# Expert rows scattered back to their tokens with the residual added in sorted order, and the weight fold ahead of the first experts

## Chip, cores and metric

The kernel runs on one core of a Trainium2 chip. The metric is the device time of one execution in microseconds (us); a kernel's time is the median of its runs. Engines are named as in the profile: PE (TensorE), DVE (VectorE), ACT (ScalarE), POOL (GpSimd) and SP (SyncE, which here only issues transfers).

## The reference

Three layers over x of 4 x 1024 tokens of 256 numbers, all float32:

```python
x = x + 0.5 * ffn(layernorm(x))     # first pass, "f1"
x = x + attention(layernorm(x))     # 8 heads of 64, keys and values from a latent of 64
x = x + 0.5 * ffn(layernorm(x))     # second pass, "f2", the same weights

def ffn(h):                          # 8 experts, each token goes to one
    logits = h @ gate_w.T
    rw = sigmoid(max(logits)); e = argmax(logits)
    xs = h * rw                      # the router's weight scales the input
    return ((xs @ w_up[e].T) * silu(xs @ w_gate[e].T)) @ w_down[e].T   # inner width 128
```

## The kernel before

**Tokens and slots.** The 4096 tokens are 32 tiles of 128 rows, held in SBUF as `x_res` for the whole run. For the experts the rows are sorted: each expert gets whole tiles, so that there are 40 tiles of 128 slots (`SLOT_TILES`), some of whose slots are empty.

**An expert pass** ("f1" and "f2") goes through these steps:

1. DVE takes statistics of the rows (L285), norms them, PE turns them and computes the logits. DVE finds each token's expert (`dve_route`, L337 to 413). PE adds up ranks (`pe_ranks`, L457 to 459). DVE makes one-hot tables of each token's slot: `hot_hi` (which of 40 tiles), `hot_lo` (which of 128 rows, L399), and `hot_id`, which is `hot_hi` times the token's tile number (DVE, L404) and times its row number (ACT, `act_hot_id`, L451). PE multiplies `hot_lo` by `hot_id` over the 32 tiles (`pe_tokens`, L444, 80 columns). DVE turns the result into `token_of`, the list of the token in each slot (L413).
2. At the same time ACT norms all rows and scales them by the sigmoid (`act_scaled_rows`, L476), and SP stores them to DRAM as `scaled_x`, two tiles at a time (`sp_scaled_rows`, L492).
3. POOL gathers one slot tile after another from `scaled_x` by `token_of` with an indirect DMA (`pool_sorted_rows`, L509), four tiles ahead of PE at most: it waits until PE has turned the tile that holds the buffer.
4. The expert loop of 40 tiles is written as a pipeline. For each tile, PE turns the rows (L544), multiplies by gate and up (L560), turns the hidden rows (L569) and multiplies by down (L576). DVE copies the turned rows out of PSUM (L635, L641) and multiplies the gate by up (L647). ACT applies silu (L613), copies the result out of PSUM (`y_out`, L606) and issues its store to `sorted_y` in DRAM, in sorted order (L619).
5. After all 40 stores POOL gathers the results back into token order, one token tile at a time, by `slots` (`pool_gather`, L675), and DVE adds half of them to `x_res` (`dve_gathered`, L683); in the first pass it takes the statistics for the attention from the sum at once. In the second pass SP stores each finished tile to `out` (L1370).

**Between the passes.** Behind the first experts PE folds the attention's weights: eight small groups of matmuls (L1453 to 1464), each of which waits for ACT to copy the last one out of its bank (L1426 to 1435). Then come four batches of attention. Each begins with a loop that finds, for each query, the maximum over its keys (PE L720, DVE L726); the prologue of the first batch also works through the rows that come back from the gather: QT = 8 tiles first, and the others in odd places of the loop of maxima. In each batch PE multiplies queries and keys (L913, L916), ACT takes the exponential (L1120), PE multiplies by the values (L928) and by `w_vo` (L1061), and DVE adds the result to `x_res` (L1293). In the last batch the first layers of the second pass's routing run beside the attention, and ACT loads the experts' weights anew, since their place is used by the attention.

**Order.** Each engine runs one program, written out by hand (the blocks at the end of the file); engines wait on semaphores. In the blocks, POOL issues `pool_sorted_rows`, `pool_gather`, the attention's work, and then the first two again. SP's queue (L1360 to 1372) holds the loads, the stores of the scaled rows, the attention's, the scaled rows again, and the output. PE runs transposes, ranks, tokens, experts, fold, attention, and then the same four steps for "f2".

## Time and profile before

| | |
|---|---|
| median of 3 runs | 1233.26 us (1230.51 to 1238.82) |
| the profiled execution | 1230.36 us, of which its span holds 1228.5 |
| busy, share of the span | PE 1015.6 us (83%), DVE 793.1 (65%), POOL 676.8 (55%), ACT 488.7 (40%) |
| chain that ended last | PE 60%, DVE 10%, "issue" 9%, ACT 8%, POOL 7%, DMA 3% |

The span runs from the first to the last recorded instruction of one execution. Stages in it: routing of the first pass to 82 us, its experts to 153, the way back, the fold and the prologue to 236, the attention to 1034, routing of the second pass to 1088, its experts to 1162, the way back and the output to the end. In a timeline, a row is: start and duration in us, engine (with q for its queue of issued instructions), line, operation, destination and sources with their sizes, how many instructions the row joins, and in brackets the idle time before them and what ended it. In the windows, a clock of 1.00 is 2.4 GHz for TensorE and 0.50 is 1.2 GHz; that column says 1.00 in the first 88 us too, where the durations of the matmuls are those of 1.2 GHz.

### The profile page before, as it was taken

To read this page: it belongs to the slowest core of one execution; us is meant where nothing else is said; L and a number is where in the kernel's file an instruction comes from. 1 tells how busy PE (TensorE), PEld (TensorE's weight loads), DVE (VectorE), ACT (ScalarE), POOL (GpSimd) and SP (SyncE) were. 2 spreads that over 40 slices of the span, in tenths; PEclk is the share of its full clock that TensorE was granted. 3 is DMA by queue.
4 is the path that set the end of the run, shared out by engine and by line. 5 is a ranking of instruction groups with operands and counts; after the bars stand their busy time and mean duration, and the time that the engine had idled before them with its cause. 6 is when DMAs were issued, how large, how long until landed. Compare 5 with 4: busy or idle time off the path is not lost.

```text
span 1228.5 us, 17831 instructions
## 1 busy us (share of the span) xinstructions
PE 1015.6 (83%) x5480; PEld 586.7 (48%) x5481; DVE 793.1 (65%) x1211; ACT 488.7 (40%) x760; POOL 676.8 (55%) x385
## 2 busy tenths in 40 slices
PE   5849974599999989999998999998999999559700
PEld 5838842244444544444454444445455555448600
DVE  6565557667878747787873877877667744555431
ACT  1353430344444434444434444442455554344300
POOL 0025353277677537677644677773677785035371
PEclk9999967699999989999998999999999999669955
DMA  8045522000000100000010000001002000145453
GB/s 286 11 162 155 146 76 91 20 2 1 1 1 1 44 2 1 1 1 1 1 44 2 1 1 1 1 1 44 1 1 99 6 1 1 48 145 163 128 147 122
DMA packets 39484, 60.26 MB, mean 49 GB/s; under 512 B 5872, under 2 KB 33008, under 8 KB 38384
## 3 DMA queue, kind: packets, MB, share of 16 engines
q1 hardware_dynamic: 19424, 25.30, 5.8%
q0 software_dynamic: 6912, 18.88, 5.8%
q10 hardware_dynamic: 13072, 15.09, 3.5%
q8 instruction: 45, 0.74, 0.3%
q14 instruction: 31, 0.25, 0.1%
HBM read 30.81 MB, written 23.07 MB: 44 GB/s over the span
## 4 chain that ended last, share of the span: by engine, by line
PE 60%; DVE 10%; issue 9%; ACT 8%; POOL 7%; DMA 3%; DVEq 1%; ACTq 0%; POOLq 0%; SPq 0%
PE ps_o L928 14%; PE ps L913 9%; PE ps L560 6%; PE ps L720 5%; ACT arena_b L1120 5%; POOL arena_b L1322 5%; PE ps_x L700 4%; DVE maxes L726 3%; PE ps L916 3%; PE ps L1061 3%; PE ps L197 2%; PE ps_x L949 2%; ACT rows_store L476 2%; POOL arena_b L675 2%; PE ps L544 2%
## 5 line engine op out<-in xcount | busy, mean ns | idle before, releaser
L1322 POOL TENSOR_TENSOR arena_b<-arena_b 128x1024 f32<-128x1024 f32 x224 | 537.2, 2398 | 275.0 <-PE ps_o L928 168.3
L726 DVE TENSOR_REDUCE maxes<-ps 128x2 f32<-128x1024 f32 x256 | 311.8, 1218 | 183.5 <-PE ps L720 180.5
L1120 ACT ACTIVATE arena_b<-ps 128x1024 f32<-128x1024 f32 x256 | 255.7, 1024 | 190.6 <-PE ps L916 178.2
L928 PE MATMUL ps_o<-arena_b,latent_now 128*64 128x512 f32 x1024 | 261.6, 617 | 14.1 <-ACT arena_b L1120 5.1
L913 PE MATMUL ps<-q_split,keys_now 64*128 64x512 f32 x1536 | 223.7, 396 | 0.0
L509 POOL DMA_INDIRECT arena_b<-scaled_x,token_of x80 | 75.7, 947 | 179.8 <-issue 81.2
L913 PEld LDWEIGHTS ps<-q_split,keys_now 64*128 64x128 f32 x1536 | 147.6, 189 | 30.0 <-issue 2.4
L928 PEld LDWEIGHTS ps_o<-arena_b,latent_now 128*64 128x64 f32 x1024 | 53.0, 135 | 150.0 <-ACT arena_b L1120 133.1
L1239 DVE RECIPROCAL rows_store<-rows_store 128x256 f32<-128x256 f32 (+1 forms) x72 | 112.6, 1565 | 12.0 <-ACT rows_store L1131 12.0
L916 PE MATMUL ps<-q_shift 64*128 64x512 f32 x512 | 102.0, 393 | 0.0
L675 POOL DMA_INDIRECT arena_b<-sorted_y,slots x64 | 60.7, 948 | 65.7 <-DMA sorted_y<-arena_b 26.9
L720 PE MATMUL ps<-keys_now,q_split 64*128 64x512 f32 x384 | 88.1, 454 | 3.1 <-DVE maxes L726 2.1
L560 PE MATMUL ps<-arena_a,arena_b 128*128 x320 | 86.7, 395 | 0.8 <-issue 0.8
L720 PEld LDWEIGHTS ps<-keys_now,q_split 64*128 64x128 f32 x384 | 36.6, 187 | 68.1 <-issue 47.2
L1061 PE MATMUL ps<-w_vo,arena_b 128*128 128x256 f32 x256 | 59.4, 386 | 7.6 <-DVE x_res L1293 5.0
L647 DVE TENSOR_TENSOR arena_b<-arena_b,ps 128x128 f32<-128x128 f32 x80 | 23.1, 288 | 57.9 <-issue 37.5
L560 PEld LDWEIGHTS ps<-arena_a,arena_b 128*128 128x128 f32 x320 | 56.7, 198 | 7.5 <-issue 2.0
L1061 PEld LDWEIGHTS ps<-w_vo,arena_b 128*128 128x128 f32 x256 | 47.4, 190 | 23.1 <-DVE arena_b L1246 11.5
L720 PE MATMUL ps<-keys_next,q_split 64*128 64x512 f32 x128 | 34.0, 527 | 27.1 <-DVE maxes L726 25.7
L613 ACT ACTIVATE arena_b<-ps 128x128 f32<-128x128 f32 x80 | 22.2, 277 | 84.2 <-PE ps L560 75.6
L700 PE MATMUL ps_x<-arena_a,w_qk 128*128 (+1 forms) x112 | 55.6, 619 | 0.0
L683 DVE SCALAR_TENSOR_TENSOR x_res<-arena_b,x_res 128x256 f32<-128x256 f32 (+1 forms) x64 | 27.0, 422 | 43.7 <-DMA arena_b<-sorted_y,slots 38.4
(175 smaller groups left out, 1125.6 us busy)
## 6 DMA issues: line engine op xcount, KB each, us to landing
sorted_y<-arena_b ACTq DMA_DIRECT2D x80, 128.0 KB
scaled_x<-rows_store SPq DMA_DIRECT2D x32, 256.0 KB, 2.1
x_res<-x_in SPq DMA_DIRECT2D x4, 1024.0 KB, 13.4
keys_now<-keys_next SPq DMA_DIRECT2D x4, 1024.0 KB, 4.7
out<-x_res SPq DMA_DIRECT2D x32, 128.0 KB
arena_a<-w_gu SPq DMA_DIRECT2D x1, 2048.0 KB, 15.8
arena_a<-w_gu ACTq DMA_DIRECT2D x1, 2048.0 KB, 7.7
arena_b<-scaled_x,token_of POOLq DMA_INDIRECT x80
```

The source lines that it names most:

```text
L560: last = nc.tensor.matmul(banks[2 + k % 2][:, 0:2 * INNER], rows_t[:, k % 2, c * P:(c + 1) * P], gu_rows[:, ds(e * (DC * 2 * INNER) + c * ...
L675: pool.indirect_dma_start(rows_back[:, k, :], None, sorted_y[:, :], bass.IndirectOffsetOnAxis(ap=slots[:, t:t + 1], axis=0)) \
L700: last = nc.tensor.matmul(bank, w_qk[:, d, slot, :], xn_t[:, d, ds(tokens, HALF)], start=(d == 0), stop=(d == DC - 1))
L720: last = nc.tensor.matmul(ps_m[a], q_hi[h, slot, qt * P:(qt + 1) * P], keys[h, k_hi, half * HALF:(half + 1) * HALF], start=True, stop=True)
L726: nc.vector.tensor_reduce(maxes[:, 2 * m:2 * m + 2], ps[2][:, :, :], AX_X, ALU.max) \
L913: nc.tensor.matmul(ps_s[n % 2][:, a, :], keys_now[h, key, k], query[h, p, q], start=(key == k_hi and query is q_hi), stop=False)
L916: last = nc.tensor.matmul(ps_s[n % 2][:, a, :], shift_ones[h, :], shift_row[h, q], start=False, stop=True)
L928: last = nc.tensor.matmul(ps_o[h, :], latent_now[:, kt, :], src, start=(kt == 0), stop=(kt == KT - 1))
L1061: last = nc.tensor.matmul(ps_m[t % 2][:, 0:D], att_o[:, p, t * P:(t + 1) * P], w_vo[:, p, :], start=(p == 0), stop=(p == PAIRS - 1))
L1120: nc.scalar.activation(dst, ps_s[n % 2][:, :, :], ACT.Exp, scale=SCALE).then_inc(sem("exp_done"), 1)
L1239: nc.vector.reciprocal(inv, inv).then_inc(sem("inverted"), 1)
L1322: nc.gpsimd.tensor_tensor(t, t, probs[kt % PROBS].rearrange("p a n -> p (a n)"), ALU.add) \
```

## The change

**Rows.** POOL now gathers the raw rows (from the input in the first pass, from the DRAM buffer `x_late` in the second) instead of normed and scaled ones, with eight buffers (`HELD`) instead of four. `act_scaled_rows` and `sp_scaled_rows` go, and with them `scaled_x`. The layernorm moves into the weights and the scale: subtracting a row's mean is multiplying by a constant matrix, so PE multiplies the gate and up weights of all experts by that `centre` matrix once (`pe_centre`, copied back by ACT), in the first pass ahead of the experts; SP stores the centred weights for the second pass, and ACT loads those instead of the raw ones. What is left is one factor for each row, the inverse deviation times the sigmoid. It is brought into sorted order by one more product like that for the list: DVE splits it in three bf16 parts, makes `hot_scale`, PE multiplies (`pe_slot_scales`) and DVE adds the parts (`scale_of`). It is applied in the silu (ACT) and in the gate's product (DVE).

**Residual and way back.** DVE adds half of the expert's result to the gathered row while it is still in sorted order (`add_rows`, into `y_rows`). POOL then scatters the 128 rows of a finished slot tile to their tokens' places with an indirect DMA, to `x_mid` in the first pass and to the output in the second. Empty slots get an index past the end (`token_to`) and are left out by the bounds check. `sorted_y`, the gathers back, the additions in token order and SP's stores of the output go. In the first pass SP loads `x_mid` back into `x_res`, eight loads of four tiles, and DVE takes the statistics from these. SP stores `x_res` to `x_late` behind each batch's attention; POOL's second list of gathers waits for all of these.

**Engines.** In the expert loop ACT takes over the two copies out of PSUM from DVE, and DVE takes the result from ACT. POOL's order is: eight gathers, then for each tile its scatter and the gather of the tile eight further on. The memsets for the shift rows move to the start of POOL's program, into an own buffer. The product for the list is 120 columns wide instead of 80, since it also marks the empty slots.

**Fold.** The fold of the attention's weights moves from behind the first experts to the place between the ranks and the product for the list, on PE and on ACT (`act_hot_id` of the first pass comes behind it).

```diff
+HELD = 2 * RING
...
-FOLD_O = (7, 4)
+FOLD_O = (7, 2)
...
+            scale, rest = st[:, 4, :], st[:, 5, :]
+            dve.wait_ge(sem(f"scale_{tag}"), 1)
+            link(nc.vector.tensor_copy(scale_part[:, 0, :], scale))
+            link(nc.vector.tensor_tensor(rest, scale, scale_part[:, 0, :], ALU.subtract))
+            link(nc.vector.tensor_copy(scale_part[:, 1, :], rest))
+            link(nc.vector.tensor_tensor(rest, rest, scale_part[:, 1, :], ALU.subtract))
+            link(nc.vector.tensor_copy(scale_part[:, 2, :], rest))
+            for j in range(PARTS):
+                nc.vector.tensor_tensor(hot_scale[:, :, j, :], hot_hi,
+                                        scale_part[:, j, :].unsqueeze(2).to_broadcast(highs), ALU.mult) \
+                    .then_inc(sem(f"hot_scale_{tag}"), 1)
             dve.wait_ge(sem(f"tokens_{tag}"), 1)
-            parts = banks[5][:, 0:2 * SLOT_TILES].rearrange("p (a h) -> p a h", a=2)
+            parts = banks[5][:, 0:3 * SLOT_TILES].rearrange("p (a h) -> p a h", a=3)
...
+            link(nc.vector.scalar_tensor_tensor(in_tile, parts[:, 2, :], spare[:, 0:1], ids, ALU.mult, ALU.add))
+            nc.vector.tensor_scalar(token_to[:, :], in_tile, spare[:, 0:1], None, ALU.subtract) \
+                .then_inc(sem(f"token_to_{tag}"), 1)
...
+        def dve_slot_scales(dve, tag):
+            dve.wait_ge(sem(f"slot_scales_{tag}"), 1)
+            parts = banks[4][:, 0:PARTS * SLOT_TILES].rearrange("p (a h) -> p h a", a=PARTS)
+            nc.vector.tensor_reduce(scale_of[:, :], parts, AX_X, ALU.add).then_inc(sem(f"scale_of_{tag}"), 1)
...
+        def pe_slot_scales(pe, tag):
+            pe.wait_ge(sem(f"hot_scale_{tag}"), PARTS)
+            for t in range(NT):
+                last = nc.tensor.matmul(banks[4][:, 0:PARTS * SLOT_TILES], hot_lo[:, t, :],
+                                        hot_scale[:, t, :, :].rearrange("p a h -> p (a h)"),
+                                        start=(t == 0), stop=(t == NT - 1))
+            last.then_inc(sem(f"slot_scales_{tag}"), 1)
+        def pe_centre(pe, experts):
+            for e in experts:
+                if e >= 2:
+                    pe.wait_ge(sem("centred"), e - 1)
+                for c in range(DC):
+                    for d in range(DC):
+                        last = nc.tensor.matmul(banks[6 + e % 2][:, c * 2 * INNER:(c + 1) * 2 * INNER],
+                                                centre[:, int(c != d), :], gu_sb[:, e, d, :],
+                                                start=(d == 0), stop=(d == DC - 1))
+                last.then_inc(sem("centre_made"), 1)
+        def act_centre(act, experts):
+            for e in experts:
+                act.wait_ge(sem("centre_made"), e + 1)
+                nc.scalar.activation(gu_sb[:, e, :, :], banks[6 + e % 2].rearrange("p (c n) -> p c n", c=DC), ACT.Copy) \
+                    .then_inc(sem("centred"), 1)
...
+        def pool_rows(pool, tag, source, target):
+            def gather(t):
+                pool.indirect_dma_start(rows_in[:, t % HELD, :], None, source,
+                                        bass.IndirectOffsetOnAxis(ap=token_of[:, t:t + 1], axis=0)) \
+                    .then_inc(sem(f"in{t % HELD}_{tag}"), 16)
+            def scatter(t):
+                pool.wait_ge(sem(f"y_ready_{tag}"), t + 1)
+                pool.indirect_dma_start(target, bass.IndirectOffsetOnAxis(ap=token_to[:, t:t + 1], axis=0),
+                                        y_rows[:, t % RING, :], None, bounds_check=target.shape[0] - 1,
+                                        oob_is_err=False).then_inc(sem(f"y_stored{t % RING}_{tag}"), 16)
             pool.wait_ge(sem(f"token_of_{tag}"), 1)
+            for t in range(HELD):
+                gather(t)
+            pool.wait_ge(sem(f"token_to_{tag}"), 1)
             for t in range(SLOT_TILES):
...
+                scatter(t)
+                if t + HELD < SLOT_TILES:
+                    gather(t + HELD)
...
             def tile(t, k, ahead):
                 if in_range(t):
                     silu(t, k)
+                if in_range(t + 2):
+                    copy_in(t + 2, (k + 2) % HELD)
+                if in_range(t - 1):
+                    copy_hidden(t - 1, (k - 1) % HELD)
...
+                nc.vector.scalar_tensor_tensor(hid[:, k % 2, :], banks[2 + k % 2][:, INNER:2 * INNER],
+                                               scale_of[:, ds(t, 1)], silu_g[:, k % 2, :], ALU.mult, ALU.mult) \
+                    .then_inc(sem(f"hid_{tag}"), 1)
+            def add_rows(t, k):
+                dve.wait_ge(sem(f"down_{tag}"), t + 1)
+                if old(t, RING):
+                    r = k % RING
+                    dve.wait_ge(sem(f"y_stored{r}_{tag}"), 16 * (t // RING) if isinstance(t, int) else (t - r) * 4)
+                nc.vector.scalar_tensor_tensor(y_rows[:, k % RING, :], banks[6 + k % 2][:, 0:D], 0.5, rows_in[:, k, :],
+                                               ALU.mult, ALU.add).then_inc(sem(f"y_ready_{tag}"), 1)
...
+        def sp_mid_loads(sp):
+            for k in range(RING):
+                sp.wait_ge(sem(f"y_stored{k}_f1"), 16 * (SLOT_TILES // RING))
+            for g in range(MID_LOADS):
+                n = NT // MID_LOADS
+                sp.dma_start(x_res[:, g * n * D:(g + 1) * n * D].rearrange("p (t d) -> p t d", d=D),
+                             mid_tiles[:, g * n:(g + 1) * n, :]).then_inc(sem(f"mid_loaded{g}"), 16)
...
         def act_attention(act):
             act_std(act, "att", 0, QT)
+            act.wait_ge(sem("centred_stored"), 16)
...
-                        act.dma_start(gu_sb, w_gu).then_inc(sem("experts_loaded_f2"), 16)
+                        act.dma_start(gu_rows, w_centred).then_inc(sem("experts_loaded_f2"), 16)
...
+            def arrived(t):
+                n = NT // MID_LOADS
+                if t % n == 0:
+                    dve.wait_ge(sem(f"mid_loaded{t // n}"), 16)
+                tile_stats(t, "att")
...
+            def late_rows(t0, n, added):
+                sp.wait_ge(sem("att_added"), added)
+                sp.dma_start(late_tiles[:, ds(t0, n), :],
+                             x_res[:, ds(t0 * D, n * D)].rearrange("p (t d) -> p t d", d=D)) \
+                    .then_inc(sem("late_stored"), 16)
...
+                t0 = sp.snap(b * QT)
+                late_rows(t0, QT, QT * b + QT)
             pairs(BATCH - 1, True)
+            for t in range(NT - QT, NT, 2):
+                late_rows(t, 2, t + 2)
...
-            sp_scaled_rows(sp, "f1")
+            sp.wait_ge(sem("centred"), EXPERTS)
+            sp.wait_ge(sem("y_ready_f1"), RING)
+            sp.dma_start(w_centred, gu_rows).then_inc(sem("centred_stored"), 16)
+            sp_mid_loads(sp)
             sp_attention(sp)
-            sp_scaled_rows(sp, "f2")
-            with sp.Fori(0, NT) as t:
-                col = sp.snap(t * D)
-                sp.wait_ge(sem("ffn_added_f2"), t + 1)
-                sp.dma_start(out_tiles[:, ds(t, 1), :], x_res[:, ds(col, D)].unsqueeze(1)) \
-                    .then_inc(sem("out_stored"), 16)
-            sp.wait_ge(sem("out_stored"), 16 * NT)
+            for k in range(RING):
+                sp.wait_ge(sem(f"y_stored{k}_f2"), 16 * (SLOT_TILES // RING))
...
-            pool_sorted_rows(pool, "f1")
-            pool_gather(pool, "f1")
+            pool_fill_shift(pool)
+            pool_rows(pool, "f1", x_rows, x_mid)
             pool_attention(pool)
-            pool.wait_ge(sem("valued"), STEP_B * BATCH)
-            pool_sorted_rows(pool, "f2")
-            pool_gather(pool, "f2")
+            pool.wait_ge(sem("late_stored"), 16 * (BATCH - 1 + QT // 2))
+            pool_rows(pool, "f2", x_late, out_rows)
...
                 dve_tile_experts(dve, tag, ends)
+                dve_slot_scales(dve, tag)
                 dve_experts(dve, tag)
                 if tag == "f1":
                     dve_attention(dve)
-                else:
-                    dve_gather(dve)
...
-            act_scaled_rows(act, "f1")
-            act_experts(act, "f1")
             for p in range(PAIRS):
...
+            act_hot_id(act, "f1")
+            act_centre(act, range(EXPERTS))
+            act_experts(act, "f1")
...
-            pe_tokens(pe, "f1")
-            pe_experts(pe, "f1")
-            pe.wait_ge(sem("y_ready_f1"), SLOT_TILES)
             pe.wait_ge(sem("raw_loaded"), 64)
...
             pe.wait_ge(sem("fold_copied"), 4 * PAIRS)
+            pe_tokens(pe, "f1")
+            pe_slot_scales(pe, "f1")
+            pe.wait_ge(sem("experts_loaded_f1"), 32)
+            pe.wait_ge(sem("centre_ready"), 2)
+            pe_centre(pe, range(EXPERTS))
+            pe_experts(pe, "f1")
+            pe.wait_ge(sem("y_ready_f1"), SLOT_TILES)
             pe_attention(pe)
             pe_transposed(pe, "f2")
             pe_ranks(pe, "f2")
             pe_tokens(pe, "f2")
+            pe_slot_scales(pe, "f2")
```

## Rows read from the trace of the kernel before

**Rows 1.** Windows by stage: PE, PEld, DVE, ACT, POOL busy, clock, DMA, GB/s.

```profile
153.00:236.00 83.00, 44.34 (x135) 21.48 (x135) 56.80 (x126) 17.53 (x37) 31.73 (x36) 0.63 0.23 70
...
236.00:1034.00 798.00, 759.04 (x4257) 382.26 (x4257) 560.80 (x522) 362.78 (x463) 536.29 (x224) 0.99 0.03 10
...
1091.00:1162.00 71.00, 68.69 (x360) 57.87 (x360) 35.91 (x120) 26.36 (x80) 35.69 (x38) 0.97 0.49 143
...
1162.00:1228.50 66.50, 0.00 (x0) 0.00 (x0) 13.60 (x32) 0.00 (x0) 30.43 (x32) 0.52 0.43 130
```

**Rows 2.** Timeline of POOL, first experts: start, us, what [idle before <- releaser].

```profile
78.58 1.10 POOL L509 DMA_INDIRECT arena_b<-scaled_x,token_of  x1 [76.05 <-issue]
...
79.98 0.94 POOL L509 DMA_INDIRECT arena_b<-scaled_x,token_of  x1 [0.30 <-issue]
...
139.62 0.94 POOL L509 DMA_INDIRECT arena_b<-scaled_x,token_of  x1 [0.68 <-PE ps L544]
```

**Rows 3.** Timeline of PE, ACT and DVE, the first pass's lists.

```profile
58.39 1.06 PE L459 MATMUL ps<-arena_a,ones 128*128 128x256 f32 x2
...
69.96 1.35 ACT L451 ACTIVATE hot_id<-hot_hi,my_p 128x1280 bf16<-128x1280 bf16 x1
...
70.20 1.48 DVE L404 TENSOR_TENSOR hot_id<-hot_hi,count_p 128x1280 bf16<-128x1280 bf16 x1
...
71.61 3.49 DVE L399 TENSOR_TENSOR hot_lo<-st,count_p 128x1024 bf16<-128x1024 f32 x3
...
71.75 0.72 PE L444 MATMUL ps<-hot_id,hot_lo 128*128 128x80 bf16 x8 [12.29 <-DVE hot_id L404]
...
76.37 0.18 DVE L413 CAST token_of<-arena_a 128x40 int32<-128x40 f32 x1
```

**Rows 4.** Timeline of PE: gate and up, the fold, the projection.

```profile
83.85 2.07 PE L560 MATMUL ps<-arena_a,arena_b 128*128 x4 [0.41 <-issue]
...
139.29 1.03 PE L560 MATMUL ps<-arena_a,arena_b 128*128 x4
...
162.00 1.11 PE L1459 MATMUL ps<-arena_b 64*128 64x64 f32 x4
...
164.08 1.11 PE L1459 MATMUL ps_o<-arena_b 64*128 64x64 f32 x4
...
1031.96 3.72 PE L1061 MATMUL ps<-w_vo,arena_b 128*128 128x256 f32 x16
```

**Rows 5.** Timeline of five engines: first and last steps of the expert stages.

```profile
81.62 0.66 PE L544 MATMUL ps<-ident,arena_b 128*128 128x128 f32 x2 [5.75 <-DMA arena_b<-scaled_x,token_of]
...
147.09 0.38 PE L544 MATMUL ps<-ident,arena_b 128*128 128x128 f32 x2
...
152.53 0.82 ACTq L619 DMA_DIRECT2D sorted_y<-arena_b  x2
...
1085.63 0.18 DVE L413 CAST token_of<-arena_a 128x40 int32<-128x40 f32 x1
...
1088.28 0.96 POOL L509 DMA_INDIRECT arena_b<-scaled_x,token_of  x1 [53.37 <-DMA scaled_x<-rows_store]
...
1099.61 0.38 ACT L606 ACTIVATE arena_b<-ps_o 128x256 f32<-128x256 f32 x1
```

**Rows 6.** Timeline of DVE and SP: statistics of loaded rows, the last stores.

```profile
6.75 3.90 DVE L285 BATCH_NORM_STATS2 stats<-x_res  x8 [6.75 <-DMA x_res<-x_in]
...
167.46 0.43 DVE L285 BATCH_NORM_STATS2 stats<-x_res 128x6 f32<-128x256 f32 x1
...
1167.81 58.98 SPq L1370 DMA_DIRECT2D out<-x_res  x32
```

**Rows 7.** Windows and timeline of PE in the loop of maxima.

```profile
196.00:198.00 2.00, 0.50 (x2) 1.00 0.24 66
...
198.00:200.00 2.00, 0.79 (x2) 0.56 0.23 66
...
216.96 0.79 PE L720 MATMUL ps<-keys_next,q_split 64*128 64x512 f32 x2 [1.32 <-DVE maxes L726]
```

212 lines of the change are left out of this document (75 added, 137 removed).

## The prediction

> **What bounds the kernel now.** I read the windows by stage first [rows 1]. The attention (236 to 1034) keeps PE at 759 of 798 us, and the change leaves its loops alone, so everything lies in the two expert passes and what hangs on them. In the second expert stage (1091 to 1162) PE is busy for 68.7 of 71 us and POOL for half of it. In the 83 us after the first stage PE is at 44 and POOL at 32 us, and in the last 66.5 us PE does nothing: POOL gathers rows back and SP stores them.
>
> Then the timeline of POOL [rows 2]: gathers that wait for nothing start 1.25 us apart (0.95 us and a gap of 0.30). Inside the expert stage a gather comes only each 1.62 us (0.94 and 0.68 of waiting for PE). So PE's four steps for a tile set the pace, 1.62 us, and POOL has 0.37 us to spare.
>
> **The change part by part: the expert loop.** One gather for each of 40 tiles becomes a gather and a scatter, both POOL instructions, in one order: scatter t, gather t+8. No row shows a scatter. From below I take the 0.41 us that ACT needs to issue a store of the same 128 KB (0.82 for two) [rows 5]; from above the 1.84 us per store of SP's last 32 (58.98/32) [rows 6]. It is nearest to the gather, being the same instruction on the same engine with the same 128 rows, so I take 1.25 with its gap. A tile then costs POOL 2.50 us, against PE's 1.62: **POOL becomes the bound**. The ends are 0.71 + 1.25 = 1.96 and 1.84 + 1.25 = 3.09 us a tile. Queued behind each scatter are the next gather and so PE's turn of that tile; eight tiles held cover it, since a landing takes 3.0 us (gather at 78.58, PE's turn at 81.62) [rows 2, 5]. ACT and DVE swap copies and additions: each has two or three operations a tile, like the 0.38 us that ACT took for a tile's result [rows 5], under the 2.50.
>
> **First pass, ahead of the experts.** The fold of the weights moves from behind the experts to 59.45, where PE has finished the ranks (58.39 + 1.06) [rows 3]. PE is at 1.2 GHz there: still at 83.85 the gate-up group takes 2.07 us, and 1.03 at 139.29 [rows 4]. The fold's eight steps then cost 2.08 us each (162.00 to 164.08), 16.6 us, to 76.1. That overfills PE's gap of 12.29 us, which ended at 71.75; behind it wait ACT's hot_id (1.35 us) and PE's token matmuls [rows 3]. Those are 120 columns wide instead of 80: 4 x 0.72 becomes 2.9 to 4.3, I take 3.5, so they end at 81.4 (76.1 + 0.4 + 1.35 + 3.5). DVE is behind as well: from the end of hot_lo at 75.10 five small operations (about 0.2 each, as the 0.18 of L413) and three products like L404's 1.48 last to 80.5. The list, three small DVE operations after the token matmuls (0.6), stands at 82.0 instead of 76.55 (76.37 + 0.18), and gathering starts at 82.1 instead of 78.58. The wait for the scaled rows, 2.0 us from list to gather, goes, and less than the list's own 5.5 us of delay.
>
> The new PE work comes next: slot scales, 32 narrow matmuls, 3.5 us, to 84.9; then the centring, 32 matmuls of 128x256. At 2.4 GHz each costs 0.465 us (3.72 for eight of L1061), at 1.2 GHz 1.03 (2.07 for two) [rows 4]: 14.9 us or 33. PE is cold and then densely busy, so I take 4 us at the low level: 17.1, to 102.0, and 0.7 for the last copy. PE's first turn is at 102.8 instead of 81.62: **21 us late**. Eight gathers are hidden under that.
>
> **First pass, experts and after.** From the first gather to the first result it took 11.7 us in the second pass (1088.28 to 1099.61 + 0.38), of which 3.0 is the landing [rows 5]; with PE warm I take 7.5 for the remaining 8.7. First result at 110.3. From there POOL runs: scatter 31 starts 31 x 2.50 later, at 187.8; a gather and eight scatters follow at 1.25 each, so scatter 39 starts at 199.05. PE's own tail is hidden: 3.0 of landing and 5.9 (last turn ending at 147.47, last stores issued by 153.35) [rows 5] end earlier. The scatter lands 3.0 later, at 202.1.
>
> Then SP loads rows in order, 512 KB at a time, and the statistics of eight tiles need two loads. From below two stores' landing of 3.0, from above the 6.75 us that DVE waited for the first 1 MB at the start [rows 6]; I take 5.5, and 1.9 for the last four statistics (3.90 for eight): 209.5. Before, the eighth tile's statistics ended at 167.89 [rows 6]. That is **+41.6**. The eight return gathers that this replaces ran at 1.25 and cost only 10 us on that path.
>
> The additions removed from DVE lie mostly beside PE in the loop of maxima: PE takes 0.79 and waits 1.32 for DVE's maximum [rows 7], a pace of 2.11 that stays. I count 2.0 us for four row pairs, two odd places and the last tile: **-2.0**. Costed at nothing: SP's 1 MB stores of x_late, one a batch, whose wait for the batch's last addition holds up the next shift rows (PE itself waits for that addition before it starts the next batch, and needs those rows blocks later) (in the last batch four small ones, ahead of 40 us of routing); the 2 MB store of the centred weights, beside the expert stage, 85 us ahead of ACT's wait for it; POOL's memsets, moved to the start where POOL waits for the list. Without its cover the large store would cost up to the 6.75 us of a first load [rows 6].
>
> The Trainium skill (DMA: Bandwidth & Descriptors, Anatomy of one DMA — SWDGE (gpsimd) path) gives a transfer issued by POOL 2.0 us plus its bytes over 436e3 per us, an estimate of 2.3 for 128 KB; the row has 3.0 for a gather, and no run here shows a scatter. By that page both ends would come 0.7 us sooner and the sum would be 1.4 lower.
>
> **Second pass.** The list came at 1085.81 (1085.63 + 0.18) and the first gather at 1088.28 [rows 5]; by the same DVE work (1.0 + 4.45) the list comes at 1090.5, the gather at 1090.6: 2.3 late. The first result, before at 1099.99, comes at 1102.7 (0.4 for a later activation table). Scatter 31 is at 1180.2, scatter 39 at 1191.45, landed at 1194.5, and nothing follows: return gathers and SP's 59 us of stores are gone [rows 6]. The span ended at 1228.5: **-34.0**. The scaled rows' activations and stores are gone too: the 2.5 us between list and gather that they cost are in the 2.3.
>
> **Sum.** 41.6 - 2.0 - 34.0 = +5.6 us on a span of 1228.5; this execution took 1230.36, the median of three is 1233.26. I forecast 1238.9, written **1239**. Under 1% either way (12.3 us) counts as no change, about what a measurement of this kernel can tell.
>
> **Rivals.** *Scatter dearer, so slower (chance 0.17).* It writes rows to scattered places and compares each index with a bound, which the gathers do not. Each 0.1 us more costs 78 x 0.1 = 7.8 us (39 scatters per pass stand on the path), so 0.09 us decides for slower by 1%. At the upper end, 0.59 more, it is +46: 1285. For it: the bound is new. Against: all 80 gathers take the same time, so it is the count of rows that is paid.
>
> *PE falls to 1.2 GHz in the expert stages, so slower (0.10).* Under POOL's pace PE is idle for 0.9 of each 2.50 us. In the loop of maxima its clock fell from 1.00 to 0.56 with 0.5 to 0.8 us of work in 2.0 [rows 7]. At half clock a tile needs 3.25 us instead of 1.62, 0.75 above POOL: 31 x 0.75 x 2 = 47, or 24 if half the time: 1263 to 1286. Against: PE is busy for 65%, there for 25 to 40%. The Trainium skill (TensorE: Matmul & The Clock Gate, Why this matters for your kernels) lays mid-kernel drops to long idle gaps between bursts; by that this rival would have no chance. The row disagrees, since those gaps were short (1.32 us), and the measurement decides.
>
> *POOL does not bind, so faster (0.14).* A scatter costs little more than ACT's store issue: 1.96 us a tile, 31 x 0.54 x 2 + 2.4 = -36: 1203. For it: half of the 1.25 could be work that only a gather has. Against: as above.
>
> *The fold or the centring is mispriced (0.09).* The fold at 2.4 GHz takes 1.2 us off the path; the centring at 1.2 GHz throughout adds 16: 1255. That the fold does not fit its gap is already in the sum.
>
> **How the numbers follow.** Forecast as worked out 0.50, its own range 1229 to 1250 (first result 3 us either way in each pass, loads 2, centring to half of its bound). Faster by over 1% (under 1221) holds the cheap scatter and a little of the forecast's edge: 0.15. Slower (over 1245.6) holds the dear scatter 0.17, the clock 0.10, most of the mispriced centring 0.07, and 0.06 of the forecast's own upper edge: 0.40. The same: the rest, 0.45. The range 1215 to 1280 leaves the cheapest scatters and the dearest and coldest out, about 0.2.
>
> **What would show it.** POOL's starts 1.25 us apart without waits through both expert stages, and about 2.5 us per tile between PE's gate-up groups, show the bound; waits of POOL for DVE's results refute it. First turn near 103 shows the centring, the statistics of the eighth tile near 209 the first pass, the second pass's end 104 us after its first gather the gain. A scatter that takes POOL other than 0.95 us makes the prediction wrong by 78 times the difference.

## The result and the profile after

| | before | after |
|---|---|---|
| median, us (10 runs each, side by side) | 1232.13 (1228.83 to 1238.82) | 1287.92 (1284.83 to 1293.3) |
| profiled span, us | 1228.5 | 1282.7 |
| first gather, pass 1 / pass 2, us | 78.58 / 1088.28 | 82.64 / 1146.88 |

The ratio is 1.0455 (95% interval 1.0431 to 1.0479): the change makes the kernel 56 us slower. The forecast was +5.6 us, and 1288 lies above the range (1215 to 1280).

Windows by stage of the kernel after come first (stretch, its length, then PE, PEld, DVE, ACT and POOL busy with instruction counts, clock, DMA share, GB/s). They answer to [rows 1].

```profile
110.00:222.00 112.00, 75.80 (x324) 54.55 (x322) 26.32 (x75) 32.65 (x108) 70.28 (x72) 0.93 0.29 94
222.00:231.00 9.00, 0.00 (x0) 0.00 (x0) 2.92 (x10) 0.00 (x0) 0.93 (x1) 0.50 0.65 211
...
1161.00:1273.00 112.00, 80.16 (x326) 56.37 (x324) 26.45 (x75) 32.00 (x107) 70.13 (x71) 0.90 0.24 75
1273.00:1282.70 9.70, 0.00 (x0) 0.00 (x0) 0.00 (x0) 0.00 (x0) 0.97 (x1) 0.50 0.01 0
```

From first scatter to last, an expert stage takes 112 us. In it no engine is busy for more than 72%: PE 76 to 80 us, POOL 70. A kernel bound by POOL, as forecast, would show POOL without gaps but the 0.30 us between its instructions. The timeline of POOL shows the pace (start, us, what, idle before and who ended it; it answers to [rows 2]):

```profile
123.71 1.01 POOL L534 DMA_INDIRECT x_mid<-arena_b,token_to  x1 [3.59 <-DVE arena_b L679]
125.02 0.98 POOL L528 DMA_INDIRECT arena_b<-x_in,token_of  x1 [0.31 <-issue]
126.30 1.00 POOL L534 DMA_INDIRECT x_mid<-arena_b,token_to  x1 [0.30 <-issue]
...
135.59 0.97 POOL L528 DMA_INDIRECT arena_b<-x_in,token_of  x1 [0.30 <-issue]
140.33 1.00 POOL L534 DMA_INDIRECT x_mid<-arena_b,token_to  x1 [3.77 <-DVE arena_b L679]
```

A scatter (L534) takes 1.00 us beside a gather's 0.97, a pair 2.59: the forecast 2.50 was close. But POOL mostly issues four or five pairs back to back and then stands for 1.2 to 3.8 us until DVE's result of the next tile (L679) is there. Counted by the starts of these results, the first 31 tiles cost 3.05 us each in the first pass and 3.10 in the second. Who is late? ACT and PE in the same stretch:

```profile
129.24 0.38 ACT L635 ACTIVATE arena_b<-ps 128x256 f32<-128x256 f32 x1 [1.92 <-issue]
...
131.02 0.37 ACT L649 ACTIVATE arena_b<-ps,scale_of 128x128 f32<-128x128 f32 x1 [1.23 <-PE ps L588]
135.19 0.38 ACT L635 ACTIVATE arena_b<-ps 128x256 f32<-128x256 f32 x1 [3.81 <-PE ps L572]
...
138.24 0.37 ACT L649 ACTIVATE arena_b<-ps,scale_of 128x128 f32<-128x128 f32 x1 [2.49 <-PE ps L588]
```

```profile
128.76 0.44 PE L572 MATMUL ps<-ident,arena_b 128*128 128x128 f32 x2 [1.51 <-DMA arena_b<-x_in,token_of]
...
130.63 0.38 PE L572 MATMUL ps<-ident,arena_b 128*128 128x128 f32 x2
...
132.08 1.12 PE L588 MATMUL ps<-arena_a,arena_b 128*128 x4 [0.96 <-issue]
...
135.81 1.13 PE L588 MATMUL ps<-arena_a,arena_b 128*128 x4 [1.84 <-issue]
```

One turn of PE (L572) ended at 129.20 and ACT's copy of it (L635) started at 129.24. The next ended at 131.01, and ACT, done with its silu at 131.39 and next in line to copy, started at 135.19: about 4 us for a signal that took 0.04 a tile earlier. PE's gate-up group had ended at 133.20, and ACT's silu of it came at 138.24. Such waits of ACT without visible cause, from the moment when its last instruction and the results that it needs were done, add up to 43 us in the first pass's experts and 45 in the second's. This happens while POOL issues its row transfers back to back.

Whose signals are late stands in the trace's records of semaphore updates (a semaphore is the counter by which one engine tells another that a result is there). Each recorded update is set against the newest instruction that can have sent it. Between 110 and 204, 40 of 103 updates of PE come more than 1 us after that instruction ended, the latest 4.6 us; all 107 of ACT and DVE come within 0.012 us. In the first experts of the kernel before (104 to 150) all 89 of PE come within 0.015 us. A few of PE's late updates pass while POOL issues, most of them together when it rests: seven, for results that ended from 133.20 to 137.58, are recorded between 138.03 and 138.30, in PE's order, 1.5 us after POOL's gather of 135.59 ended. So in this stage it is PE's signals that are held, not those of ACT and DVE.

### The profile page after: what moved, and what is told of

The parts are those of the page before. It is cut to its first block, busy times and chain, and to the rows that moved or that the text cites. A ratio compares the mean times of both kernels' runs of the same rounds, so it can differ in the third digit from the quotient of the medians.

```text
span 1282.7 us, 17576 instructions
## 1 busy us (share of the span) xinstructions
PE 1070.8 (83%) x5608; PEld 613.6 (48%) x5609; DVE 759.1 (59%) x1089; ACT 480.1 (37%) x784; POOL 698.3 (54%) x402
## 4 chain that ended last, share of the span: by engine, by line
PE 54%; issue 13%; DVE 11%; POOL 7%; ACT 7%; DMA 4%; another core or an unknown queue 3%; DVEq 0%; ACTq 0%; POOLq 0%; SPq 0%
PE ps_o L938 13%; PE ps L923 9%; POOL arena_b L1334 5%; ACT arena_b L1131 5%; PE ps L730 5%; PE ps_x L710 4%; DVE maxes L736 3%; PE ps L588 3%; PE ps L926 3%; PE ps L1071 3%; PE ps L208 2%; PE ps_x L959 2%; DMA arena_b<-x_in,token_of 2%; PE ps L223 1%
## 5 line engine op out<-in xcount | busy, mean ns | idle before, releaser
L670 DVE SCALAR_TENSOR_TENSOR arena_b<-ps,scale_of,arena_b 128x128 f32<-128x128 f32 x80 | 28.1, 351 | 183.6 <-ACT arena_b L649 110.5
L588 PE MATMUL ps<-arena_a,arena_b 128*128 x320 | 98.2, 434 | 22.9 <-issue 11.4
L926 PE MATMUL ps<-shift_sb 64*128 64x512 f32 x512 | 101.6, 392 | 0.0
L528 POOL DMA_INDIRECT arena_b<-x_in,token_of x40 | 39.0, 974 | 90.4 <-DVE token_of L435 78.5
L528 POOL DMA_INDIRECT arena_b<-x_late,token_of x40 | 38.8, 970 | 68.0 <-DVE token_of L435 56.1
L534 POOL DMA_INDIRECT x_mid<-arena_b,token_to x40 | 40.0, 1000 | 49.5 <-DVE arena_b L679 39.8
L572 PE MATMUL ps<-ident,arena_b 128*128 128x128 f32 x160 | 35.5, 308 | 33.3 <-DMA arena_b<-x_late,token_of 17.3
L649 ACT ACTIVATE arena_b<-ps,scale_of 128x128 f32<-128x128 f32 x80 | 29.5, 368 | 87.9 <-PE ps L588 58.6
L635 ACT ACTIVATE arena_b<-ps 128x256 f32<-128x256 f32 x80 | 30.7, 384 | 81.6 <-PE ps L572 43.5
L534 POOL DMA_INDIRECT out<-arena_b,token_to x40 | 39.9, 998 | 36.6 <-DVE arena_b L679 23.4
```

Source lines behind the costliest of these rows:

```text
L528: pool.indirect_dma_start(rows_in[:, t % HELD, :], None, source, bass.IndirectOffsetOnAxis(ap=token_of[:, t:t + 1], axis=0)) \
L534: pool.indirect_dma_start(target, bass.IndirectOffsetOnAxis(ap=token_to[:, t:t + 1], axis=0), y_rows[:, t % RING, :], None, bounds_check=t ...
L588: last = nc.tensor.matmul(banks[2 + k % 2][:, 0:2 * INNER], rows_t[:, k % 2, c * P:(c + 1) * P], gu_rows[:, ds(e * (DC * 2 * INNER) + c * ...
L926: last = nc.tensor.matmul(ps_s[n % 2][:, a, :], shift_ones[h, :], shift_row[h, q], start=False, stop=True)
```

## Experiments

### One kind of row transfer instead of two

`e1_plain_stores` is the kernel after with each scatter replaced by a plain store of 128 consecutive rows, issued by SP:

```diff
-                scatter(t)
                 if t + HELD < SLOT_TILES:
+                    pool.wait_ge(sem(f"y_ready_{tag}"), t + 1)
                     gather(t + HELD)
...
+        def sp_plain_stores(sp, tag, target, tiles):
+            for t in tiles:
+                sp.wait_ge(sem(f"y_ready_{tag}"), t + 1)
+                place = target[t * P:(t + 1) * P, :] if t < NT else y_spare[(t - NT) * P:(t - NT + 1) * P, :]
+                sp.dma_start(place, y_rows[:, t % RING, :]).then_inc(sem(f"y_stored{t % RING}_{tag}"), 16)
```

> The scatter is left out: SP stores each finished tile with a plain transfer to consecutive rows instead (so rows land in sorted order), and POOL has one gather a tile. In the changed kernel the stretch from the first to the last result leaving is 111.9 us in each pass, for 40 tiles, where POOL's own pace of 2.59 us for a scatter and a gather would make it 90.5. Theory H (while POOL issues transfers back to back, PE's completion signals reach ACT and DVE 2 to 6 us late, and these holds make the 21 us) expects no holds, since POOL then rests 0.3 to 0.4 us in each 1.62: the stretch 63 to 66 us, the total 1185 to 1195. Theory R (8 gathered tiles and 4 result buffers are too few for the way from gather to scatter) expects the same, since the pace is PE's again. Rival P (POOL is not the bound, something else in the new loop is, for instance ACT's three copies) expects the stretch to stay above 85 us and the total above 1235.

`e2_plain_loads` is its mirror image: the scatters stay on POOL, and the gathers become plain loads of consecutive rows by SP:

```diff
-                if t + HELD < SLOT_TILES:
-                    gather(t + HELD)
...
+                sp.dma_start(rows_in[:, t % HELD, :], source[row:row + P, :]).then_inc(sem(f"in{t % HELD}_{tag}"), 16)
```

> The gather is left out: SP loads 128 consecutive rows for each tile with a plain transfer (so the experts get the wrong rows), and POOL has one scatter a tile. H expects no holds, as POOL issues only 1.30 us of each 1.62: stretch 63 to 68 us, total 1190 to 1200. Theory S (it is the scatter, not POOL's count, that holds PE's signals) expects the holds to remain, every 5 tiles: stretch above 80 us, total above 1225.

Measured: 1188.0 us (ratio 0.9637, 0.9589 to 0.9685) and 1193.0 (0.9677, 0.9620 to 0.9735). The tiles came at 1.91 and 1.74 us in e1, and 1.88 and 1.73 in e2 (first and second pass). Windows of e1 and then of e2, over the first experts:

```profile
104.00:180.00 76.00, 67.71 (x343) 55.49 (x341) 26.87 (x78) 36.03 (x115) 30.31 (x32) 0.96 0.50 152
```

```profile
104.00:180.00 76.00, 64.52 (x335) 52.85 (x334) 26.86 (x78) 34.79 (x113) 39.02 (x40) 0.98 0.43 138
```

PE is busy for 85 to 89% again. Both kernels move at least as many bytes as the kernel after, and each keeps one of its two transfers. So neither the scatter nor the gather by itself holds the stage up, and everything else in the change's expert loop runs near PE's pace. ACT's waits without visible cause are down to 7 and 8 us in e1 and 16 and 11 in e2. Two POOL transfers a tile are needed for stalls of the size seen.

### Buffers, and room between the transfers

`e3_deep_rings` has 16 buffers of gathered rows and 8 of results instead of 8 and 4; `e4_spacer` puts a memset of about 0.38 us on POOL behind each gather of the loop.

```diff
-HELD = 2 * RING
+HELD = 4 * RING
+YR = 2 * RING
...
```

> 16 gathered tiles are held instead of 8 and 8 results instead of 4; nothing else changes. R expects the stalls to go and POOL to run at its own pace of 2.59 us a tile: 90.5 us instead of 111.9 in each pass, total 1245. H expects PE's signals to be held as before, since POOL issues without a rest just the same; PE has more tiles ahead to hide a part of it: stretch 100 to 112 us, total 1265 to 1290.

```diff
                     gather(t + HELD)
...
+                    pool.memset(idle_rows[:, :], 0.0).then_inc(sem("rested"), 1)
```

> POOL fills a small unused tile behind each gather of the loop (about 0.36 us), which spaces its transfers; it adds work to the engine that bounds. H expects the holds to become rare: 31 tiles at 2.95 us and 8 at 1.28, 101.7 us instead of 111.9 in each pass, total 1268, faster in spite of the added work. R expects the stalls to stay and the added work to come on top of it: 111.9 to 122 us, total 1288 to 1308.

Measured: 1287.3 us (1.0442, 1.0394 to 1.0491) at 3.00 and 2.96 us a tile, and 1285.7 (1.0429, 1.0399 to 1.0459) at 2.98 and 3.06. Too few buffers aren't the cause: with twice as many the pace is nearly the same. In e3 the sixteen opening gathers even delay the centring (the first turn comes at 109.0 instead of 101.0; one of ACT's copies there waits 6.5 us). The memset neither costs nor helps: it takes time that POOL would have waited. So theory H missed in e4: it expected rarer holds and 1268 us. What stays nearly the same in all of them is about 1.5 us per row transfer.

### PE's work, rows or count

`e8_half_gate` leaves out half of the gate-up contraction, and so half of each tile's largest PE step; `e10_half_gather` gathers 64 rows instead of 128 per tile (the other half of each buffer is set to zero once).

```diff
-                for c in range(DC):
+                for c in range(1):
...
```

> The changed kernel with half of the gate-and-up product left out (one of two parts of the sum over 256): PE needs 0.43 us less for a tile, 1.19 instead of 1.62; POOL's work is the same. In the changed kernel, with deeper rings and with a spacer alike, a tile takes 3.0 to 3.1 us over the first 31. Theory H1 (each of POOL's transfers takes a fixed time away from PE, so a tile costs PE's own 1.62 and what is taken) expects 2.65 us a tile, 13 us less in each pass, total 1261. Theory H2 (PE is held as long as POOL issues, whatever PE has to do) expects 3.0 to 3.1 still, total 1285 to 1290. Theory R (POOL's own pace) expects 2.59, total 1255.

```diff
-                pool.indirect_dma_start(rows_in[:, t % HELD, :], None, source,
-                                        bass.IndirectOffsetOnAxis(ap=token_of[:, t:t + 1], axis=0)) \
+                pool.indirect_dma_start(rows_in[0:64, t % HELD, :], None, source,
+                                        bass.IndirectOffsetOnAxis(ap=token_of[0:64, t:t + 1], axis=0)) \
```

> The changed kernel, with each gather bringing 64 rows instead of 128 (the other half of each tile is zero or old data, so half of the rows are wrong). In the changed kernel, with deeper rings, with a spacer and with half the gate product alike, a tile (two transfers of 128 rows) takes 3.0 to 3.1 us over the first 31. If the limit goes by rows, a tile takes three quarters of it, 2.3 us: stretch 21 to 24 us shorter in each pass, total about 1242. If it goes by transfers, whatever their rows, it stays at 3.0: total 1283 to 1290. A gather that takes POOL less than 0.97 us shows that POOL's own time goes by rows too.

Measured: 1283.8 us (1.0418) at 3.01 and 3.05 us a tile, and 1290.0 (1.0456) at 3.12 and 3.04. Half of the largest step less for PE changes the pace by 0.05 at most, so PE's work isn't the bound. The costliest groups of e10 show what the halved gather costs POOL (busy us, mean ns of one, idle before):

```profile
L528 POOL DMA_INDIRECT arena_b<-x_in,token_of x40 | 37.0, 924 | 89.3 <-DVE token_of L435 77.4
```

924 ns for 64 rows, 974 for 128 in the kernel after. It is the transfer that is paid, hardly its rows, and the pace did not move either.

`e12_extra_gather` asks from the other side: the kernel before, whose expert stage kept PE's 1.62 us a tile, with a second gather per tile into a buffer that nobody reads.

```diff
+                pool.indirect_dma_start(extra_rows[:, r, :], None, scaled_x[:, :],
+                                        bass.IndirectOffsetOnAxis(ap=token_of[:, t:t + 1], axis=0)) \
+                    .then_inc(sem(f"extra{r}"), 16)
```

> The kernel before, with one more gather of 128 rows for each tile in both expert stages, into a buffer that nothing reads; no scatter, no centring, nothing else of the change. POOL then has two row transfers a tile, as in the changed kernel, 2.50 us by its own pace; PE still needs 1.62. If the count of POOL's transfers alone sets the changed kernel's 3.0 to 3.1 us a tile (PE's signals held until POOL rests), the first 31 tiles take 2.9 to 3.1 us here too, 40 to 45 us more in each stage, total 1312 to 1325. If POOL's own pace is the limit and the changed kernel's stalls come from the scatter or from its way from gather to result, they take 2.50, 27 us more in each stage, total 1285 to 1293. If the extra gather is hidden after all, 1.62 and 1232.

Measured: 1338.3 us against 1227.8 for the kernel before beside it (1.0885, 1.0818 to 1.0952). POOL in its first expert stage (L511 the tile's gather, L518 the extra one):

```profile
104.28 0.95 POOL L511 DMA_INDIRECT arena_b<-scaled_x,token_of  x1 [2.97 <-remote]
...
113.11 0.95 POOL L511 DMA_INDIRECT arena_b<-scaled_x,token_of  x1 [1.63 <-PE ps L555]
114.37 0.94 POOL L518 DMA_INDIRECT arena_b<-scaled_x,token_of  x1 [0.30 <-issue]
...
121.94 0.95 POOL L511 DMA_INDIRECT arena_b<-scaled_x,token_of  x1 [1.62 <-remote]
...
130.79 0.95 POOL L511 DMA_INDIRECT arena_b<-scaled_x,token_of  x1 [1.63 <-remote]
```

From 113.11 to 121.94 there are six transfers, three tiles: 2.94 us a tile and 1.47 a transfer. PE's work is that of the kernel before, 1.62 us; POOL's own, by the 1.25 of [rows 2], would be 2.50. There is no scatter, no centring and no changed loop here, and still the stage runs at the pace of the kernel after. So the number of POOL's row transfers is enough to set it. The total is 13 us above the expected 1312 to 1325, which counted 31 tiles a stage: the second gather goes with all 40, and each stage lasts 51 to 55 us longer instead of 40 to 45. ACT shows the same held signals:

```profile
111.39 0.28 ACT L624 ACTIVATE arena_b<-ps 128x128 f32<-128x128 f32 x1 [3.35 <-PE ps L571]
112.84 0.38 ACT L617 ACTIVATE arena_b<-ps_x 128x256 f32<-128x256 f32 x1 [1.16 <-PE ps_o L587]
```

PE's results for these two had ended at 109.58 and 110.01, 1.8 and 2.8 us earlier. By the records of semaphore updates, 59 of 90 updates of PE come more than 1 us late here (104 to 180), against none of 84 in e1 and 12 of 105 in e2 (110 to 170).

### The held engine: SP's stores of the kernel before

The kernel before carried the sign already. While POOL gathers rows back without a pause, SP's own instructions of its store loop stretch, from 1173 to 1209. A few of its records (start in us, length in ns, instruction, line):

```
1176.960   29 MOVE               L1370
1177.578  702 DMA_DIRECT2D       L1370
...
1179.707  698 MOVE               L1370
...
1181.138  698 COMPARE_BRANCH     L1367
```

The same MOVE takes 29 ns once and 698 ns another time. This is where much of the 58.98 us of [rows 6] comes from: 12 of the 32 stores are issued by 1209, and the other 20 follow 0.88 us apart once POOL is done. `e5_act_out` moves the 32 stores from SP to ACT:

```diff
-            with sp.Fori(0, NT) as t:
...
+            with act.Fori(0, NT) as t:
```

> The kernel before, with one thing changed: the 32 stores of the output are issued by ACT, which has nothing else to do then, instead of SP. In its trace the return gathers come every 1.25 us from 1164 to 1205, and in just that stretch SP's register instructions, 41 ns otherwise, last 699 to 710 ns, so that its stores fall behind by 20 of 32 and end at 1228. Theory H (while POOL issues row transfers back to back, PE and SP are held up, ACT and DVE are not) expects ACT to keep up with DVE's additions: last addition at 1207.6, last store landed about 3 us later, 18 us less, total 1212 to 1217. Theory D (the stores wait for the DMA engines, which the gathers keep busy, whoever issues them) expects ACT to fall behind as SP did: total 1228 to 1236.

Measured: 1228.87 us, ratio 0.9965 (0.9954 to 0.9976), within the range of theory D. The issue of the stores, by the timeline of ACT:

```profile
1172.80 56.12 ACTq L1440 DMA_DIRECT2D out<-x_res  x32
```

That is 1.75 us per store, near SP's 1.84: theory H is out, and neither SP nor its queue is what is slow. Between 1185 and 1213, 19 of ACT's small instructions last 684 to 723 ns, as SP's did. The total alone doesn't refute theory D, but busy DMA engines don't explain why instructions that move nothing are stretched. If the price is one for each instruction, fewer instructions must help. `e9_grouped_out` stores the output in nine transfers written out (seven of four tiles, two of two) instead of 32 in a loop:

```diff
-            with sp.Fori(0, NT) as t:
-                col = sp.snap(t * D)
-                sp.wait_ge(sem("ffn_added_f2"), t + 1)
-                sp.dma_start(out_tiles[:, ds(t, 1), :], x_res[:, ds(col, D)].unsqueeze(1)) \
+            parts = [range(t, t + 4) for t in range(0, NT - 4, 4)] + [range(NT - 4, NT - 2), range(NT - 2, NT)]
+            for part in parts:
+                t, n = part[0], len(part)
+                sp.wait_ge(sem("ffn_added_f2"), t + n)
+                sp.dma_start(out_tiles[:, t:t + n, :], x_res[:, t * D:(t + n) * D].rearrange("p (t d) -> p t d", d=D)) \
```

> The kernel before, with the output stored by SP in 9 transfers (seven of four tiles, two of two) written out one after another, instead of 32 in a loop. The run with ACT as issuer showed that whichever engine issues the stores falls behind: its register instructions, loop branches and transfers last about 0.70 us each while POOL gathers every 1.25 us, so that a loop step of about seven instructions takes 4 to 8 us. If that is the cost (a price for each instruction of the held engine), nine stores of one or two instructions keep up: the last addition comes at 1207, the last store lands 3 to 4 us later, 16 to 18 us less, total 1214 to 1217. If it is the DMA engines' time instead (bytes, not instructions), nothing changes: 1228 to 1236.

Measured: **1217.28 us, ratio 0.9871 (0.9851 to 0.9892)**. It beats both kernels. The stores now keep up with POOL's gathers:

```profile
1172.58 36.04 SPq L1371 DMA_DIRECT2D out<-x_res  x9
```

The bytes are the same, so theory D is out. SP's nine issues last 0.37 to 0.38 us and none is stretched: shown is that nine stores written out keep up, and not a price for each instruction.

### The centring, the fold and the end

`e7_no_centre` leaves out the centring (the weights stay raw). `e6_fold_back` puts the fold behind the first experts again.

```diff
...
-            pe_centre(pe, range(EXPERTS))
             pe_experts(pe, "f1")
```

> The changed kernel with the centring of the gate and up weights left out (the experts get raw weights, so rows keep their mean). The prediction has 17.1 us for it on the path, and the trace of the changed kernel 84.48 to 100.99, 16.5 us: expects the first turn at 85 to 86 and the total 16 us less, 1271 to 1274. Theory H adds that POOL's first eight gathers then run beside PE's first expert tiles and hold them, so that up to 4 us of the 16 may be lost again: total up to 1276.

```diff
             pe_ranks(pe, "f1")
+            pe_tokens(pe, "f1")
+            pe_slot_scales(pe, "f1")
...
+            pe_experts(pe, "f1")
+            pe.wait_ge(sem("y_ready_f1"), SLOT_TILES)
             pe.wait_ge(sem("raw_loaded"), 64)
```

> The changed kernel with the fold put back behind the first experts, where the last scatters and the loads hide it. The prediction's step says that the fold overfills PE's gap and makes the list 5.5 us late (76.6 to 82.2): expects the list at 77 to 78.5, every later step of the first pass 4 to 5 us earlier, total 1282 to 1285. The rival (the list is late by DVE's and PE's wider tables, not by the fold) expects the list to stay at 81 to 82, total 1286 to 1290.

Without the centring the first scatter comes 13.5 us earlier (96.58 instead of 110.05), the last of the pass 11.8 earlier, and the kernel takes 1278.1 us (1.0371, 1.0344 to 1.0399), 9.8 less, where 12 to 16 were expected: the centring is one real cost of the change, but a fifth of it. Without the moved fold the kernel takes 1293.5 us (1.0496, 1.0466 to 1.0527). That is above both expectations, and its interval overlaps that of the kernel after, so a difference between the two isn't shown. The list starts the first gather at 81.7 instead of 82.64. So of the list's 5.8 us of delay (76.55 before, 82.34 after) the fold in its new place makes 0.9; the rest is there without it. DVE in e6:

```profile
76.56 4.29 DVE L426 TENSOR_TENSOR hot_scale<-hot_id,scale_part 128x1280 bf16<-128x1280 bf16 x3
80.77 0.19 DVE L433 COPY arena_a<-ps 128x40 f32<-128x40 f32 x1
```

Its three new products for the scale stand ahead of the list's additions and run up to them.

`e11_pool_last` lets POOL wait until its last scatters have landed before its program ends:

```diff
             pool_rows(pool, "f2", x_late, out_rows)
+            for k in range(RING):
+                pool.wait_ge(sem(f"y_stored{k}_f2"), 16 * (SLOT_TILES // RING))
```

> The changed kernel, with POOL itself waiting for its last scatters to land before its program ends. In the changed kernel the last scatter has landed at 1275.2, by SP's wait for it, but POOL's closing drain lasts from 1271.5 to 1282.5 and ends the span, 7.3 us after the landing; the prediction had the end at the landing. If the drain waits for the transfers and is slow to see them, waiting first makes it short: end at 1276, total 1280 to 1282. If it is a fixed price behind the last issue, or counts from the wait, the end stays or comes later: 1287 to 1295.

In the kernel after the last scatter landed at 1275.2 and the span ended at 1282.7: in between lies the closing DRAIN of POOL's program, an instruction of 11.0 us that began at 1271.5, beside the last issues. With the wait ahead of it the DRAIN starts at 1280.24 and lasts 8.41; the kernel takes 1291.57 us (1.0464, 1.0437 to 1.0491), a total that can't be told from that of the kernel after. So the DRAIN isn't just a wait for the landing: it costs over 8 us all the same, and waiting first only takes away what overlapped. It ends e9 too, where the last store has landed at 1210.4, POOL's DRAIN lasts from 1203.1 to 1214.0, and the span is 1214.2.

## Why the prediction was wrong, and where it was right

The forecast span was 1228.5 + 5.6 = 1234.1; measured 1282.7. The 48.6 us between them, cut at the scatters:

| stretch | forecast | measured | difference |
|---|---|---|---|
| start to scatter 39 of pass 1 | 199.05 | 221.96 | +22.9 |
| to the first gather of pass 2 | 931.1 | 924.9 | -6.2 |
| to scatter 0 of pass 2 | 12.1 | 14.2 | +2.1 |
| to scatter 39 of pass 2 | 88.75 | 112.0 | +23.2 |
| to the end | 3.0 | 9.6 | +6.6 |

**The step that failed is the pace of the expert loop.** The prediction summed POOL's own instructions, 2.50 us a tile, and took it that a POOL that is the bound is never idle; it put the way of PE's signals to ACT and DVE at nothing, without a reason. The size of POOL's work was right but for 0.09: the scatter costs 1.00 us and a gap of 0.30, just as a gather does. What failed is the conclusion. At 2.59 us a tile POOL would have lost 3 us a pass against the forecast; 20 more each came from the waits between PE, ACT and DVE, since PE's signals arrive late while POOL issues. Of the marks that the prediction set, "waits of POOL for DVE's results refute it" is what the trace shows. The rivals missed it too. The dear scatter is out (its price is that of a gather), and so is the prediction's reason against it, that the count of rows is paid (e10). The clock did fall, but behind the holds and not ahead of them. Two windows of the kernel after show this, with PE's busy time first and the clock in the third column from the right:

```profile
154.00:156.00 2.00, 0.67 (x3) 0.63 (x4) 0.73 (x3) 1.24 (x5) 0.75 (x1) 0.99 0.08 31
156.00:158.00 2.00, 2.00 (x8) 1.54 (x7) 0.94 (x4) 0.38 (x2) 1.39 (x3) 0.50 0.19 66
```

After a stretch in which PE had little to do the clock is at its lower level, 1.2 GHz, and it is back at 1.00 by 160. That this sets the pace is spoken against by e8, where the pace hardly changes with half of PE's largest step gone. By the Trainium skill (TensorE: Matmul & The Clock Gate, Why this matters for your kernels) such drops follow idle gaps between bursts. Here the trace agrees in kind: each of the nine drops in the two expert stages has a wait of PE of 1.7 to 2.5 us ahead of it.

**What the prediction had in hand and read as something else.** SP's 1.84 us per store in [rows 6] was used as an upper bound for a scatter. In part it was such a delay itself: an engine whose instructions are stretched to 0.7 us while POOL transfers rows without a pause. The question that was not asked was why SP, with nothing to do but issue, needs 1.84 us where ACT needs 0.41 [rows 5].

**Right: the first pass up to the first result.** The fold's eight steps took 2.08 us each, 59.68 to 76.4 (forecast 76.1). The list stood at 82.34 (82.0), the first gather came at 82.64 (82.1), the first turn at 100.99 (102.8) and the first scatter at 110.05 (110.3). PE there, with the gathers beginning beside it (these rows answer to [rows 3, 4]):

```profile
75.29 1.11 PE L1482 MATMUL ps<-arena_b 64*64 64x256 f32 x2
...
78.30 3.36 PE L476 MATMUL ps<-hot_id,hot_lo 128*128 128x120 bf16 x32 [1.90 <-issue]
81.45 3.19 PE L485 MATMUL ps<-hot_scale,hot_lo 128*128 128x120 bf16 x32
...
100.99 0.66 PE L572 MATMUL ps<-ident,arena_b 128*128 128x128 f32 x4 [0.69 <-ACT arena_a L505]
```

The reason for the late list was mostly wrong: e6 shows the fold at 0.9 of 5.8 us, and DVE's added products as what the list then waits for. That part of the sum came out by its two paths being equally long, as the prediction's own 80.5 for DVE beside 81.4 for PE had it. The centring took 15.8 us (84.48 to 100.30) where the prediction had 17.1. No row showed the 4 us at the low level that are in the 17.1, and PE's clock is 1.00 throughout. Instead PE waits 1.25 us there, since signals to ACT were held during the eight gathers (two waits of 2.28 us on ACT).

**Costed at nothing, and not quite.** The 2 MB store of the centred weights (116.34, 7.0 us) ran into the gathers: the gather issued at 116.56 landed 7.0 us later, and PE's turn behind it waited 3.32. This is the price that the prediction named for the case without cover, about half of it.

**The way back of the first pass** was close. The loads of `x_mid` and the statistics (rows that answer to [rows 6]) end 8.9 us after the last scatter's start; the forecast was 10.4. Most of the rest of the -6.2 in the table is the attention: from the eighth tile's statistics to its last addition (DVE, L1293 before, L1305 after) it took 881.4 us before and 874.3 after, 7.1 less where the prediction counted 2.0. Which of the removed parts gives this was not tried.

```profile
221.96 0.97 POOL L534 DMA_INDIRECT x_mid<-arena_b,token_to  x1 [0.30 <-issue]
224.13 6.87 SPq L702 DMA_DIRECT2D x_res<-x_mid  x8
227.97 2.89 DVE L296 BATCH_NORM_STATS2 stats<-x_res 128x6 f32<-128x256 f32 x8 [8.32 <-DMA x_res<-x_mid]
```

**The gain in the second pass was taken nearly whole by the pace.** From the first gather to the end it took 140.2 us before (1088.28 to 1228.5) and 135.8 after: the return gathers and the 59 us of stores are gone, but of the 36.3 us that the forecast had for this stretch (its 1090.6 to 1194.5 is 103.9) the pace took 23.2, the end 6.6 and the first result 2.1. With -4.4 there, the first pass's +58.6 (the second pass's first gather, 1146.88 against 1088.28) stands nearly alone.

**The end** was forecast at the landing of the last scatter. That POOL's program then needs 7.5 us more for its DRAIN was in no row, but it could have been read from the trace of the kernel before: there a DRAIN of nearly the same length is hidden ahead of SP's last stores. The DRAIN of before and of after (line, count, length in ns, start in us):

```profile
L72 POOLq DRAIN  x1: 11250/11250/11250, 1202.0 to 1202.0; - x1
```

```profile
L74 POOLq DRAIN  x1: 10996/10996/10996, 1271.5 to 1271.5; - x1
```

**What stays open.** Shown is that the number of POOL's row transfers in a stretch sets the pace of the expert stages (e1, e2, e12), that their rows, the buffers and PE's work don't (e10, e3, e8), and that PE's signals are what comes late there. Shown is also that ACT's instructions are stretched as SP's are when it issues the stores in a loop (e5), and that nine stores written out keep up (e9). Not shown is by which path POOL's transfers hold PE's signals, nor that the stretched instructions have the same cause: in the expert stage of the kernel after, none of ACT's 167 small instructions between 110 and 204 lasts over 63 ns. Some of PE's late updates come 0.7 or 1.4 us apart (118.03 and 118.75; 114.37 and 115.81), like the stretched instructions, which suggests one cause but doesn't show it. Whether e9 gains by fewer instructions, fewer transfers or the missing loop was not separated. Nor was it tried whether the same transfers, issued by another engine's queue, would leave the others free.

## What to carry to other kernels

Before giving POOL more row transfers, count them over the whole stage: about 1.5 us each is what a stage of dependent engines got here, whatever the 1.25 of an undisturbed row said. When a simple engine takes four times as long for an issue as another does, ask what else runs beside it before using the number. And where the engine that issues falls behind in this way, fewer and larger transfers, written out, brought more than another engine: nine stores for 32 took 16 us off the kernel before.

## What the runs showed of the hardware

- POOL's row transfers delay other engines, and not by their bytes (75 to 94 GB/s in the expert stages, against 143 before): in the first experts of the kernel after PE's signals came up to 4.6 us late, those of ACT and DVE within 0.012. While POOL gathered rows back without a pause, small instructions in the store loop of SP (before) or ACT (e5), otherwise 29 to 75 ns, lasted about 0.70 us.
- A transfer's price on POOL hardly goes by its rows: 0.92 us for 64, 0.97 for 128, 1.00 for a scatter of 128 with a bounds check, each with a gap of 0.30. Landing took about 2.5 us from the issue for a gather and 2.3 for a scatter in the kernel after. The Trainium skill (DMA: Bandwidth & Descriptors, Anatomy of one DMA — SWDGE (gpsimd) path) gives an estimate of 2.3 for these 128 KB, and the kernel after agrees within 0.3.
- A program whose last work is POOL's transfers ended 7.5 us after they had landed; with a wait for the landing ahead of the DRAIN it was 8.9 (1280.0 to 1288.9).
